# Ten weight splits go to POOL, and the second attention's first projection moves into the last two feed-forward batches

## The chip, the core and the metric

One NeuronCore of a Trainium2 chip runs the whole program: two transformer layers on eight sequences, in one launch. The metric is the device time of one execution in microseconds. The engines are PE (TensorE, the matmuls), DVE (VectorE), ACT (ScalarE), POOL (GpSimd) and SP (SyncE, which only issues DMAs here). Each runs its own instructions in order, and they wait for each other on semaphores.

## The reference

Eight batches of 256 tokens by 256 channels. Each layer normalises with a shift and scale from a modulation row, attends, adds with a gate, and does the same with a feed-forward part.

```python
mod = (silu(L0_c) @ L0_wmod).reshape(8, 6, 1, -1)      # sa, ca, ga, sb, cb, gb
h = layernorm(x) * (1 + ca) + sa
x = x + ga * attention0(h, w_qkv, w_out)     # 16 heads of 128
h = layernorm(x) * (1 + cb) + sb
x = x + gb * ffn0(h, lut, gate_idx, up_idx, down_idx)  # inner 688, weights lut[idx]
mod = (silu(L1_c) @ L1_wmod).reshape(8, 6, 1, -1)
h = layernorm(x) * (1 + ca) + sa
x = x + ga * diff_attention1(h, Wqkv, Wproj, lambdas)  # 16 heads, two maps of width 8 each, causal
h = layernorm(x) * (1 + cb) + sb
x = x + gb * moe1(h, gate_w, w1, w2)         # 8 experts, the best two
```

## The kernel before

Matmuls get their precision from two fp32r parts: every operand is kept as a high part (the value rounded) and a low part (the value minus the high part), and `three` multiplies high x high, high x low and low x high. Making the two parts is called a split.

The program runs in four stages, each over the eight batches: first attention, feed-forward, second attention, experts. The steps are numbered through, so input 16 is batch 0 of the second attention. Within a stage the order is written by hand for every engine: a loop over heads (`head_step(b, i)`) or over chunks of the inner width (`chunk(b, k)`, six of them), in which each engine works on head i, i-1, i-2 and so on at once. The first and last batch stand outside the loops.

*The first batch of the first attention* also loads and splits its weights. Twelve pieces of w_qkv (q, k, v times four groups of four heads), four of w_out (o) and six of the modulation weights ("0" and "1") come through `raw`, a ring of three slots, in the fixed order of `pieces`; SP loads piece n once piece n-3 has been used. A weight piece is used when ACT has rounded it into W and DVE has made the low part (`split`, L654 and L959). A modulation piece is used when PE has multiplied it (`modulation`, L1318). `late_pieces` says after which head each split stands. POOL in that time waits for DVE's statistics for its second `rstd_stage` (L465). At head 10 DVE turns the modulation sums into a table (`table`), at heads 12 and 13 it normalises the next batch.

*Feed-forward.* In chunk k PE multiplies gate and up (12 matmuls), and the down projection of an earlier chunk (6). In chunk 1 DVE takes the statistics of the next batch's input, which POOL has loaded into `x_early`, and in chunk 2 normalises it with POOL's rstd; PE transposes it in chunk 3, ACT applies the modulation in chunk 4 (`prep`), DVE splits it into `h` in chunk 5 (`prep_low`). Between, POOL splits weights of the later stages, one `job` a batch.

*Into the second attention.* With `h` of input 16, PE makes the narrow q and k (`narrow`, 2 x 12 matmuls), ACT and DVE split them into `qk`, SP writes the parts as rows to DRAM (`rows`, eight stores, L397 and L401) and loads them back in a stacked form, heads 0 to 7 first (`stack`, L417 and L419, half 0 and half 1). Stacked, one matmul does all three products of a split score. In the batch that is first, `narrow` stands behind the last feed-forward chunk, ahead of that chunk's last down projections. `score(0, 0)` (L1518) waits for half 0 and `exchange` writes a finished batch out and loads the next residual input.

Of the kernel before, what the change touches and what calls it, by code (L numbers as in the profile page):

```python
# [60 lines left out]
def program(nc, x_in, c_t, wmod0, wmod1, wqkv0, wout0, lut_b, ffn_idx, w_c, w_vp, lam_v, gatew, w_gu, w_d, out):  # L61
    ctx = ExitStack()
    with ctx:
# [111 lines left out]
        k_all = W[:, K0:K0 + 2048].rearrange("p (g n) -> p g n", g=4)  # L175
        q_all = [a.rearrange("p (g i n) -> p g i n", g=2, i=4) for a in (q_first, q_second)]
# [48 lines left out]
        raw_used = sem("raw_used")  # L225
        raw_hi = sem("raw_hi")
# [50 lines left out]
        splits = [x for x in pieces if x[0] not in "01"]  # L277
        mods = [x for x in pieces if x[0] in "01"]

# [72 lines left out]
        def narrow_ps(x, first=False):  # L352

            return bank[(5, 2)[x]] if first else tr_ps

        @block.sync
        def _(sp):
# [4 lines left out]
            for n, (kind, g) in enumerate(pieces):  # L362
                if n >= RING:
                    old = pieces[n - RING]
                    if old in mods:
                        sp.wait_ge(mod_ps, mods.index(old) + 1)
                    else:
                        sp.wait_ge(raw_used, splits.index(old) + 1)
# [84 lines left out]
        def _(pool):  # L453
# [29 lines left out]
            pool.wait_ge(small_in, 48)  # L483
            rstd_stage(1)
            pool.wait_ge(raw_used, len(splits))
# [154 lines left out]
        def _(act):  # L640
# [15 lines left out]
            def prep(s, tr_ps=tr_ps):  # L656
# [3 lines left out]
                for c in range(CC):  # L660
                    last = nc.scalar.activation(h_f[:, c, :], tr_ps[:, c * T:(c + 1) * T], ACT.Identity,  # L661
                                                bias=mod_now[:, c:c + 1], scale=mod_now[:, 2 + c:3 + c])
# [14 lines left out]

            split(("q", 0))
            prep(0)
            split(("k", 0))  # L680
            split(("v", 0))
            act.wait_ge(lam_ok, 1)
            nc.scalar.activation(lam_e[:, :], lam_e[:, :], ACT.Exp).then_inc(lam_exp, 1)
# [31 lines left out]
            nc.scalar.activation(warm[:, :], mhalf[:, 0:1], ACT.Exp)  # L715
            for i in range(H0):
                head_step(0, i, prev=False)
                for x in late_pieces.get(i, []):
                    if x not in mods:
                        split(x)  # L720
            with act.Fori(1, B) as b:
# [11 lines left out]
            def chunk(b, k, cur=True, prev=True):  # L733
                if k == 2 and prev:
                    finish(b + B - 1, ready=(down_done, b - 1, FK - 1))
                if k == 4 and cur:
                    prep(b + B + 1, bank[4])
# [12 lines left out]
            with act.Fori(1, B) as b:  # L750
                for k in range(FK):
                    chunk(b, k)
            def narrow(b, x, first=False):

                act.wait_ge(c_full, at(c_full, b, x))
# [956 lines left out]
```

## Time and profile before

| | |
|---|---|
| three runs | 1404.17, 1408.39, 1407.54 us, median 1407.54 |
| profiled execution | 1404.34 us, of which the span from first to last instruction is 1402.8 |
| PE busy | 1291.1 us (92%), 10052 matmuls |
| DVE busy | 1074.5 us (77%) |
| ACT busy | 797.2 us (57%) |
| POOL busy | 385.9 us (28%) |
| mean granted PE clock | 0.981 |

Busy shares are means over four stages that have different limits; what one change is worth is to be read in its own stage. Matmuls overlap in PE's pipeline, so their ends are modelled. Times within the program are microseconds from the span's first instruction.

### The profile page before, as it was taken

Reading aid. Unit: us, or ns where it says so; the run is one execution under the profiler, and the core shown is the slowest. Engines: PE = TensorE matmul, PEld = TensorE weight load, DVE = VectorE, ACT = ScalarE, POOL = GpSimd, SP = SyncE. Lnnn points to the kernel's source line nnn. Section 1 sums busy time; section 2 is a strip of 40 time slices with the busy share of each in tenths; the row PEclk is TensorE's granted clock in tenths of the full one; section 3 lists DMA queues with packets and bytes.
Section 4 is the critical chain, followed back from the end, with each engine's and each line's share of the span. In section 5 each row is a group of like instructions: output and inputs, shape, how many; then the busy total and the mean of one; then the engine's idle time right before and its main releaser. Section 6 shows DMA issues by size and latency. Waiting matters only on the chain.

```text
span 1402.8 us, 30623 instructions
## 1 busy us (share of the span) xinstructions
PE 1291.1 (92%) x10052; PEld 1229.4 (88%) x10052; DVE 1074.5 (77%) x2569; ACT 797.2 (57%) x2584; POOL 385.9 (28%) x305
## 2 busy tenths in 40 slices
PE   5989999999999999999799958899999987999997
PEld 5989999999999999999699958888888877999997
DVE  5777888788888879788555548999999974666665
ACT  4655555555555555555434348889899972333332
POOL 1002416052332506043344421333211223111211
PEclk9999999999999999999999979999999998999999
DMA  6410100000000100002232254444344500001001
GB/s 226 151 55 1 36 0 21 13 15 19 15 19 0 34 0 15 19 15 79 83 90 67 60 150 121 124 147 123 114 117 135 143 16 23 24 22 44 23 22 38
DMA packets 49324, 84.98 MB, mean 61 GB/s; under 512 B 4833, under 2 KB 23825, under 8 KB 49233
## 3 DMA queue, kind: packets, MB, share of 16 engines
q1 hardware_dynamic: 43648, 62.41, 15.0%
q0 software_dynamic: 5488, 22.01, 5.0%
q8 instruction: 24, 0.39, 0.1%
q14 instruction: 20, 0.16, 0.0%
q10 hardware_dynamic: 144, 0.02, 0.0%
HBM read 56.89 MB, written 30.15 MB: 62 GB/s over the span
## 4 chain that ended last, share of the span: by engine, by line
PE 53%; DVE 21%; ACT 13%; issue 8%; POOL 2%; DMA 2%; SPq 1%; DVEq 0%; ACTq 0%; POOLq 0%
PE bank L1327 45%; ACT pt_f L776 3%; ACT work L776 3%; DVE nmax L1134 3%; PE bank L1424 3%; ACT bank L701 2%; DVE work L1022 2%; DVE nmax L997 1%; DVE h L933 1%; DVE pt L1032 1%; ACT raw L785 1%; ACT h_f L661 1%; PE bank L1341 1%; DVE raw L1015 1%; PE bank L1537 1%
## 5 line engine op out<-in xcount | busy, mean ns | idle before, releaser
L1327 PE MATMUL bank<-h,W 128*128 128x256 f32 x3360 | 467.7, 290 | 20.7 <-DVE h L933 14.4
L1327 PEld LDWEIGHTS bank<-h,W 128*128 128x128 f32 x3360 | 426.7, 194 | 25.7 <-issue 23.2
L497 POOL TENSOR_TENSOR raw<-raw 128x660 f32<-128x660 f32 x105 | 173.1, 1649 | 284.5 <-DVE raw L1015 280.6
L696 ACT ACTIVATE ot<-bank 128x256 fp32r<-128x256 f32 x128 | 49.3, 385 | 201.6 <-PE bank L1327 201.6
L1134 DVE TENSOR_REDUCE nmax<-bank 128x2 f32<-128x256 f32 (+1 forms) x256 | 129.4, 548 | 18.7 <-PE bank L1523 18.6
L465 POOL TENSOR_TENSOR rstd<-ve,mhalf 128x2 f32<-128x2 f32 x33 | 24.3, 737 | 431.2 <-DVE ve L909 431.2
L701 ACT ACTIVATE bank<-bank,nmax 128x256 f32<-128x256 f32 x256 | 114.2, 446 | 35.4 <-DVE nmax L997 34.8
L1327 PE MATMUL bank<-qk 128*128 128x256 f32 x768 | 115.0, 286 | 15.2 <-DVE work L1022 15.2
L1327 PE MATMUL bank<-W,h 128*128 128x512 f32 (+1 forms) x480 | 124.6, 382 | 1.0 <-DVE xn L946 1.0
L776 ACT ACTIVATE work<-bank,nmax 128x128 f32<-128x128 f32 (+1 forms) x256 | 106.9, 466 | 28.3 <-DVE nmax L1134 28.2
L1327 PE MATMUL bank<-pt,W 128*128 128x256 f32 x816 | 119.8, 285 | 1.6 <-DVE pt L1262 1.6
L1327 PEld LDWEIGHTS bank<-qk 128*128 128x128 f32 x768 | 101.2, 192 | 19.6 <-issue 19.6
L1327 PE MATMUL bank<-pt,v 128*128 128x256 f32 x768 | 115.2, 286 | 2.8 <-DVE pt L1032 2.7
L1327 PE MATMUL bank<-ot,W 128*128 128x256 f32 x768 | 114.2, 285 | 3.1 <-DVE ot L1002 3.1
L823 ACT ACTIVATE work<-bank 128x256 f32<-128x256 f32 x88 | 33.8, 384 | 144.5 <-PE bank L1327 144.5
L776 ACT ACTIVATE pt_f<-bank,nmax 128x128 f32<-128x128 f32 (+1 forms) x256 | 106.0, 453 | 9.2 <-DVE nmax L1134 9.2
L1327 PEld LDWEIGHTS bank<-pt,W 128*128 128x128 f32 x816 | 107.0, 192 | 1.8 <-DVE pt L1262 1.8
L688 ACT ACTIVATE qk<-bank 128x512 fp32r<-128x512 f32 x128 | 76.7, 600 | 53.2 <-PE bank L1327 53.2
L1327 PEld LDWEIGHTS bank<-pt,v 128*128 128x128 f32 x768 | 100.9, 191 | 6.9 <-issue 4.6
L1327 PEld LDWEIGHTS bank<-ot,W 128*128 128x128 f32 x768 | 101.1, 192 | 4.0 <-DVE ot L1002 4.0
L989 DVE TENSOR_TENSOR qk<-bank,qk 128x512 fp32r<-128x512 f32 x128 | 87.6, 685 | 12.7 <-ACT qk L688 12.6
L1250 DVE TENSOR_TENSOR work<-work,bank 128x256 f32<-128x256 f32 x88 | 37.0, 421 | 75.5 <-ACT work L823 75.2
(179 smaller groups left out, 2768.0 us busy)
## 6 DMA issues: line engine op xcount, KB each, us to landing
stack_rows<-qk SPq DMA_DIRECT2D x64, 256.0 KB, 3.0
W<-stack_rows SPq DMA_DIRECT2D x16, 512.0 KB, 4.2
spare<-x_steps POOLq DMA_DIRECT2D x25, 256.0 KB, 3.1
raw<-wqkv SPq DMA_DIRECT2D x12, 512.0 KB, 4.3
x_steps<-xn SPq DMA_DIRECT2D x24, 256.0 KB, 2.2
x_cur<-x_steps SPq DMA_DIRECT2D x24, 256.0 KB, 3.0
v<-stack_rows SPq DMA_DIRECT2D x32, 128.0 KB, 4.4
W<-stack_rows SPq DMA_DIRECT2D x32, 128.0 KB, 4.7
```

What stands on the lines that cost most here:

```text
L497: nc.gpsimd.tensor_tensor(decoded, decoded, entries(j), ALU.add).then_inc(pchain, 1)
L688: nc.scalar.activation(qk[:, i % 2, 0].rearrange("p m n -> p (m n)"), bank[i % 2][:, :], ACT.Copy).then_inc(qk_hi, 1)
L696: nc.scalar.activation(ot[:, n % 4, 0, :], bank[4][:, 0:T], ACT.Copy).then_inc(o_hi, 1)
L701: last = nc.scalar.activation(bank[2][:, t * T:(t + 1) * T], bank[2][:, t * T:(t + 1) * T], ACT.Exp, bias=nmax[:, n % 2, t:t + 1], accum_o ...
L776: last = nc.scalar.activation(pc(i)[:, m, t * P:t * P + keys], scores(i, t)[:, m * keys:(m + 1) * keys], ACT.Exp, bias=nmax1[:, i % 4, t, ...
L823: nc.scalar.activation(sg[:, k % 2, :], bank[k % 3][:, 0:T], ACT.Silu).then_inc(eg_silu, 1)
L989: nc.vector.tensor_tensor(qk[:, i % 2, 1].rearrange("p m n -> p (m n)"), bank[i % 2][:, :], qk[:, i % 2, 0].rearrange("p m n -> p (m n)"). ...
L1022: nc.vector.tensor_tensor(probs[:, n % 2], bank[2][:, :].rearrange("p (t n) -> p t n", t=TT), repeat(rden[:, n % 2, :], 2, T), ALU.mult).t ...
L1134: last = nc.vector.tensor_reduce(nmax1[:, i % 4, t, :], scores(i, t)[:, 0:2 * keys].rearrange("p (m n) -> p m n", m=2), AX, ALU.max, negat ...
L1250: nc.vector.tensor_tensor(gated(k), sg[:, k % 2, :], bank[k % 3][:, T:2 * T], ALU.mult).then_inc(eg_up, 1)
L1327: ins = nc.tensor.matmul(ps, w(j, wp), m(j, mp), start=(first and j == 0 and a == 0), stop=(last and j == n - 1 and a == 2), **kw)
L1424: last = nc.tensor.transpose(bank[3][:, k * T + q * P:k * T + (q + 1) * P], probs[:, n % 2, q, k * P:(k + 1) * P], ident[:, :])
```

## The change

Ten of the sixteen weight pieces, all of w_out and groups 1 to 3 of k and v, are split by POOL with a cast and a subtraction; ACT and DVE keep the four q pieces, k0 and v0. Small constants and the table load of ACT's exponential change places. And for input 16 the statistics and the normalisation stand in chunks 4 and 5 of feed-forward batch 6, the transposes, `prep` and `prep_low` in chunks 0 and 1 of batch 7, and `narrow` in its chunks 2 to 4. Its split `h` gets a place of its own, `h_early`, which is the second half of the stacked k; so SP's second half of the stack waits for the values, which read it last (`v1_full`).

```diff
+        h_early = W[:, K0 + 1024:K0 + 2048].rearrange("p (a c n) -> p a c n", a=2, c=CC)
...
-        splits = [x for x in pieces if x[0] not in "01"]
+        on_pool = [x for x in pieces if x[0] == "o" or x[0] in "kv" and x[1] > 0]
+        splits = [x for x in pieces if x[0] not in "01" and x not in on_pool]
...
-            return bank[(5, 2)[x]] if first else tr_ps
+            return bank[(5, 4)[x]] if first else tr_ps
...
-            with sp.Fori(B, 2 * B - 1) as s:
+            with sp.Fori(B, 2 * B - 2) as s:
                 exchange(s, x_steps[s + B])
                 stored(s)
             rows(0, first=True)
+            exchange(2 * B - 2, x_steps[3 * B - 2])
             stack(0, 0, first=True)
+            stored(2 * B - 2)
             sp.wait_ge(stack_in[0], at(stack_in[0], 0, 5 * 16 - 1))
+            sp.sem_inc(sp_carrier, 1)
+            sp.wait_ge(v1_full, at(v1_full, 0))
             sp.sem_inc(sp_carrier, 1)
             stack(0, 1, first=True)
...
+            def split(x):
+
+                n, m = pieces.index(x), on_pool.index(x)
+                pool.wait_ge(raw_in[n % RING], 16 * (n // RING + 1))
+                nc.gpsimd.tensor_copy(wa(x, 0), slot(n)).then_inc(pool_hi, 1)
+                pool.wait_ge(pool_hi, m + 1)
+                nc.gpsimd.tensor_tensor(wa(x, 1), slot(n), wa(x, 0).bitcast(F32), ALU.subtract).then_inc(pool_used, 1)
+
+            for x in on_pool[:-1]:
+                split(x)
             rstd_stage(1)
+            split(on_pool[-1])
...
             dve.wait_ge(x_first, 16)
             moments(0, x_cur)
             prep_apply(0, x_cur)
+            split(("q", 0))
             shifts()
             modulation(0)
-            split(("q", 0))
+            split(("k", 0))
             prep_low(0)
-            split(("k", 0))
             split(("v", 0))
...
+                if k == 1 and final:
+                    prep_low(b + B + 1, dst=h_early)
+                if k in (3, 4) and final:
+                    narrow(0, k - 3, first=True)
...
+                if k == 4 and ahead:
+                    dve.wait_ge(early_in, at(early_in, b + 1, 15))
+                    dve.sem_inc(carrier, 1)
+                    dve.sem_inc(mod_cp, 1)
+                    moments(b + B + 2, x_early)
+                if k == 5 and ahead:
+                    prep_apply(b + B + 2, x_early, xn_early)
...
-                if k == 3 and cur:
+                if k == (0 if final else 3) and cur:
                     prep(b + B + 1, xn_early, bank[4])
+                if k in (2, 3) and final:
+                    narrow(0, k - 2, first=True, h=h_early)
...
-            values(0)
+            values(0, h_early)
```

Three places in the instruction order show it. The first is POOL's start, before, from the loads of the small tensors to the first loop:

```order
L465 TENSOR_TENSOR rstd<-ve,mhalf 128x2
L481 DMA x_steps<-x_in 32x16384
L482 DMA x_steps<-x_in 16x8192
L465 TENSOR_TENSOR rstd<-ve,mhalf 128x2
L489 DMA raw<-ffn_idx 128x660
```

Now, as far as the third piece (k1, v1, o0; L500 is the cast, L502 the subtraction, L476 the rstd):

```order
L476 TENSOR_TENSOR rstd<-ve,mhalf 128x2
L492 DMA x_steps<-x_in 32x16384
L493 DMA x_steps<-x_in 16x8192
L500 CAST W<-raw 128x2x512
L502 TENSOR_TENSOR W<-raw,W 128x2x512
L500 CAST W<-raw 128x2x512
L502 TENSOR_TENSOR W<-raw,W 128x2x512
L500 CAST W<-raw 128x1024
L502 TENSOR_TENSOR W<-raw,W 128x1024
```

Eighteen new instructions stand between the two rstd, and the tenth piece stands behind the second.

The second is PE at the end of the feed-forward loop, before. The loop holds batches 1 to 7; the 24 matmuls are the two narrow products, the row with `W,h` is the values, the last ones the first scores:

```order
L1481 COMPARE_AND_BRANCH
L1327 MATMUL bank<-h,W 128x256 x24
L1327 MATMUL bank<-pt,W 128x256 x12
L1350 MATMUL bank<-ident,y_t 128x128 x4
L1327 MATMUL bank<-W,h 128x256 x12
L1518 MATMUL bank<-W,v 128x256 x2
```

And now, where batch 7 stands behind the loop (`bank<-W` are the products with h_early, which lies in W):

```order
L1375 MATMUL bank<-h,W 128x256 x12
L1375 MATMUL bank<-pt,W 128x256 x6
L1389 MATMUL bank<-ident,spare 128x128 x4
L1375 MATMUL bank<-h,W 128x256 x12
L1375 MATMUL bank<-pt,W 128x256 x6
L1375 MATMUL bank<-h,W 128x256 x12
L1375 MATMUL bank<-W 128x256 x12
L1375 MATMUL bank<-h,W 128x256 x12
L1398 MATMUL bank<-ident,y_t 128x128 x4
L1375 MATMUL bank<-W 128x256 x12
L1375 MATMUL bank<-pt,W 128x256 x12
L1375 MATMUL bank<-h,W 128x256 x12
```

The transposes of input 16 have moved behind the first products of the batch, and the narrow products behind those of chunks 2 and 3; 18 matmuls of the down projection and the last transposes follow without them.

The third is SP after the feed-forward loop, before (rows out, then both halves of the stack, then the exchange of batch 15):

```order
L397 DMA stack_rows<-qk 16x8x512 x2
L401 DMA stack_rows<-qk 16x8x512 x2
L397 DMA stack_rows<-qk 16x8x512 x2
L401 DMA stack_rows<-qk 16x8x512 x2
L417 DMA W<-stack_rows 128x2x512
L419 DMA v<-stack_rows 32x2x512 x4
L417 DMA W<-stack_rows 128x2x512
```

Now:

```order
L404 DMA stack_rows<-qk 16x8x512 x2
L408 DMA stack_rows<-qk 16x8x512 x2
L404 DMA stack_rows<-qk 16x8x512 x2
L408 DMA stack_rows<-qk 16x8x512 x2
L385 DMA x_steps<-xn 128x2x256
L386 DMA x_cur<-x_steps 128x2x256
L424 DMA W<-stack_rows 128x2x512
L426 DMA v<-stack_rows 32x2x512 x4
L424 DMA W<-stack_rows 128x2x512
```

The exchange of batch 14, which was the loop's last round, now stands between the rows and the stack.

## Rows read from the trace of the kernel before

**Rows 1.** Stretches: length, busy of PE, PEld, DVE, ACT, POOL; granted clock, DMA.

```profile
31.36:83.90 52.54, 51.92 (x419) 50.28 (x417) 41.66 (x77) 32.11 (x73) 0.00 (x0) 1.00 0.42 133
...
97.81:108.33 10.52, 10.24 (x67) 9.35 (x67) 6.85 (x14) 4.43 (x11) 0.00 (x0) 0.84 0.01 4
```

**Rows 2.** Waits, 14 to 110 us: total us, times, longest.

```profile
POOL rstd L465 <- DVE ve L909: 75.8, 1, 75.8
...
PE bank L1318 <- DMA raw<-wmod: 0.6, 1, 0.6
```

**Rows 3.** Timeline, heads 0 and 1: start, us, instruction [idle before].

```profile
16.82 1.23 DVE L959 SCALAR_TENSOR_TENSOR W<-raw,W 128x1024 fp32r<-128x1024 f32 x1 [1.03 <-ACT W L654]
...
18.59 2.53 PE L1327 MATMUL bank<-W,h 128*128 128x512 f32 x6
...
27.28 1.40 PE L1327 MATMUL bank<-qk 128*128 128x256 f32 x6 [2.58 <-DVE work L1022]
```

**Rows 4.** Timeline, heads 8 to 13: q3's split, two scores of PE.

```profile
68.28 1.22 DVE L959 SCALAR_TENSOR_TENSOR W<-raw,W 128x1024 fp32r<-128x1024 f32 x1
...
86.04 0.95 PE L1327 MATMUL bank<-qk 128*128 128x256 f32 x6 [2.14 <-DVE work L1022]
...
97.81 0.95 PE L1327 MATMUL bank<-qk 128*128 128x256 f32 x6 [2.10 <-DVE work L1022]
```

**Rows 5.** DVE by shape, 15 to 92 us, POOL idle: busy, mean ns.

```profile
L959 DVE SCALAR_TENSOR_TENSOR W<-raw,W 128x1024 fp32r<-128x1024 f32 x14 | 17.1, 1223 | 1.5 <-ACT W L654 1.3
L989 DVE TENSOR_TENSOR qk<-bank,qk 128x512 fp32r<-128x512 f32 x13 | 8.9, 688 | 4.4 <-ACT qk L688 4.2
```

**Rows 6.** Timeline, feed-forward batches 6 and 7 and the first score.

```profile
785.49 0.76 POOL L568 DMA_DIRECT2D spare<-x_steps  x1 [1.07 <-DVE spare L918]
...
790.02 1.35 POOL L533 TENSOR_TENSOR W<-raw,W 128x512 fp32r<-128x512 f32 x1
...
791.08 0.58 DVE L931 CAST h<-h_f 128x512 fp32r<-128x512 f32 x1 [0.86 <-PE bank L1327]
...
792.52 1.69 PE L1327 MATMUL bank<-h,W 128*128 128x256 f32 x12 [0.87 <-DVE h L933]
...
796.92 3.04 PE L1327 MATMUL bank<-h,W 128*128 128x256 f32 x24
...
800.55 0.66 PE L1341 MATMUL bank<-ident,spare 128*128 128x128 f32 x4
...
807.68 3.10 PE L1327 MATMUL bank<-h,W 128*128 128x256 f32 x24 [0.73 <-DVE h L933]
...
810.07 1.26 SPq L397 DMA_DIRECT2D stack_rows<-qk  x2
...
814.86 1.70 PE L1327 MATMUL bank<-W,h 128*128 128x256 f32 x12 [1.05 <-DVE xn L946]
...
826.26 0.80 PE L1518 MATMUL bank<-W,v 128*128 128x256 f32 x2 [9.70 <-DMA v<-stack_rows]
```

**Rows 7.** Busy us by stretch, as group 1, ahead of and in the first scores.

```profile
822.00:826.00 4.00, 0.00 (x0) 0.00 (x0) 0.00 (x0) 0.00 (x0) 0.00 (x0) 0.50 0.78 224
826.00:830.00 4.00, 3.69 (x16) 3.41 (x17) 1.91 (x7) 0.99 (x5) 0.00 (x0) 0.54 0.55 138
```

**Rows 8.** POOL by shape, whole program: its splits in the feed-forward stage.

```profile
L533 POOL TENSOR_TENSOR W<-raw,W 128x512 fp32r<-128x512 f32 x20 | 26.5, 1324 | 1.7
...
L532 POOL CAST W<-raw 128x512 fp32r<-128x512 f32 x20 | 12.3, 613 | 13.0 <-DMA raw<-w_d 11.9
```

**Rows 9.** DMA issues of the program: count, KB each, median us to landing.

```profile
spare<-x_steps POOLq DMA_DIRECT2D x25, 256.0 KB, 3.1
raw<-wqkv SPq DMA_DIRECT2D x12, 512.0 KB, 4.3
```

**Rows 10.** DVE by shape, 120 to 660 us, POOL decoding beside it.

```profile
L989 DVE TENSOR_TENSOR qk<-bank,qk 128x512 fp32r<-128x512 f32 x108 | 73.9, 684 | 6.0 <-ACT qk L688 6.0
...
L953 DVE COPY x_cur<-x_next 128x512 f32<-128x512 f32 x7 | 10.0, 1430 | 0.2
```

**Rows 11.** Timeline of DVE: the same copy where POOL runs nothing.

```profile
684.13 0.45 DVE L953 COPY x_cur<-x_next 128x512 f32<-128x512 f32 x1
```

More of the change, by code:

```diff
@@ L749, in _ @@
                 chunk(0, k, prev=False)
-            with act.Fori(1, B) as b:
+            with act.Fori(1, B - 1) as b:
                 for k in range(FK):
                     chunk(b, k)
-            def narrow(b, x, first=False):
-                act.wait_ge(c_full, at(c_full, b, x))
-                if not first and x == 0:
-                    act.wait_ge(rows_out, at(rows_out, b - 1, 8 * 16 - 1))
-                nc.scalar.activation(qk[:, 0, x].rearrange("p m n -> p (m n)"), narrow_ps(x, first)[:, :], ACT.Copy
-                                     ).then_inc(c_hi, 1)
-            chunk(B, 0, cur=False)
-            narrow(0, 0, first=True)
-            narrow(0, 1, first=True)
-            for k in range(1, 3):
+            for k in range(FK):
+                chunk(B - 1, k, final=True)
+            for k in range(3):
                 chunk(B, k, cur=False)
@@ L1050, in _ @@
                 for x in late_pieces.get(i, []):
-                    if x not in mods:
+                    if x in splits:
                         split(x)
+                if i == 5:
+                    constants()
+                if i == 7:
+                    lam_end()
                 if i == 10:
@@ L1457, in down, with narrow, chunk @@
                 last.then_inc(down_done, 1)
-            def chunk(b, k, cur=True, prev=True):
+            def narrow(b, x, first=False, h=h):
+                if x == 0:
+                    pe.wait_ge(h_ok, at(h_ok, b + 2 * B))
+                elif not first:
+                    pe.wait_ge(c_ok, at(c_ok, b, 0))
+                for m in range(2):
+                    last = three(narrow_ps(x, first)[:, m * T:(m + 1) * T], lambda j, a: WC[:, a, 2 * m + x, j, :],
+                                 lambda j, a: h[:, a, j, :], CC)
+                last.then_inc(c_full, 1)
+            def chunk(b, k, cur=True, prev=True, final=False):
                 if cur:
@@ L1480, in _, with values @@
                 chunk(0, k, prev=False)
-            with pe.Fori(1, B) as b:
+            with pe.Fori(1, B - 1) as b:
                 for k in range(FK):
                     chunk(b, k)
-            def narrow(b, x, first=False):
-                if x == 0:
-                    pe.wait_ge(h_ok, at(h_ok, b + 2 * B))
-                elif not first:
-                    pe.wait_ge(c_ok, at(c_ok, b, 0))
-                for m in range(2):
-                    last = three(narrow_ps(x, first)[:, m * T:(m + 1) * T], lambda j, a: WC[:, a, 2 * m + x, j, :],
-                                 lambda j, a: h[:, a, j, :], CC)
-                last.then_inc(c_full, 1)
             pe.wait_ge(wc_ok, 2)
-            narrow(0, 0, first=True)
-            narrow(0, 1, first=True)
+            for k in range(FK):
+                chunk(B - 1, k, final=True)
             for k in range(4):
                 chunk(B, k, cur=False)
-            def values(b):
+            def values(b, h=h):
                 for t in range(TT):
```

105 lines of the change are left out of this document (62 added, 43 removed).

## The prediction

> **What bounds the kernel now.** I read the busy time by stretch first, then the waits, then the timeline around the two places that the change touches.
>
> *First batch of the first attention.* The reader is to see in [rows 1] that the chain of waits, which is full of DVE lines here, misleads. Between 31.36 and 83.90 us PE is busy for 51.92 of 52.54 us at granted clock 1.00: it is PE that sets the pace, and DVE with its weight splits runs just fast enough. The only hole there is a 0.6 us wait for a modulation piece [rows 2]. PE's real losses are three waits for DVE, 2.58, 2.14 and 2.10 us long [rows 3, 4], and a stretch after the third at granted clock 0.84 [rows 1], which I cut where batch 1's first products start, at 108.33. The levels are 1.2 and 2.4 GHz, so that stretch lost 0.16 x 10.52 = 1.7 us of full speed. So the 10 splits moved off DVE (1.22 us each, 12.2 us, [rows 5]) and ACT are worth their time only near those holes.
>
> *Between feed-forward and second attention.* In [rows 6] PE ends the last feed-forward work and the values at 814.86 + 1.70 = 816.56 and then does nothing until 826.26, 9.70 us, because the first scores need the stacked rows: narrow products (807.68, two of 12 matmuls), split by ACT and DVE, eight stores, the first half loaded back. The granted clock has dropped to half by then [rows 7].
>
> **The change part by part: first batch.** *POOL's price.* One piece is 1024 columns, twice the rows of [rows 8]: cast 2 x 0.61, subtraction 2 x 1.32, about 3.9 us; ten pieces 39 us. POOL sits idle for 75.8 us there, until its second rstd [rows 2]. The ring still has three slots, so the question is whether a piece comes late. The tightest are v3 and o2: v3's load waits for DVE's third q split (68.28 + 1.22 = 69.5 us [rows 4]), lands 4.3 us later [rows 9], is split by about 78; o2 follows at about 82. Head 12, which needs them, multiplies after 86.04 [rows 4]. The tenth piece waits behind the second rstd and ends near 96, while batch 1 begins at 108. So POOL's time costs nothing while this 4 us cover lasts; beyond it each microsecond is PE's.
>
> *Start.* q0 and k0 are split before h is ready, so the first products come earlier. But the values behind them need v0's split, whose load still waits for the first modulation: it ends at 16.82 + 1.23 = 18.05, and values started at 18.59 [rows 3]. q1's split stays on DVE ahead of the first maximum, and the wait at 27.28 stays. Gain 0.35 us. Moving the exponential table load and the constants (they go to heads 5 to 7, where DVE has slack) is part of that.
>
> *The modulation hole.* Its piece was loaded late because k2's split was late; POOL does k2 earlier. Gain 0.6.
>
> *Heads 10 to 13.* At 86.04 PE waited 2.14 us: DVE had done one split and the modulation table. Without the split (1.2) about 0.95 stays. At 97.81 it waited 2.10 us: DVE had done o2's split, statistics, o3's split. Two splits less, 2.4 us, closes it. Gain 1.2 + 2.1 = 3.3. Without that wait I expect the clock not to fall, 1.5 of the 1.7 us.
>
> *Sharing with POOL.* The trace has no split on POOL beside DVE in this stage, so I bound it. Operations that read PSUM are the bulk: the q/k low part takes 688 ns with POOL idle [rows 5] and 684 ns in the batches where POOL decodes [rows 10], so nothing. A copy from SBUF to SBUF takes 1430 ns beside POOL [rows 10] and 0.45 us without [rows 11]. So the remaining three splits, the constants, the table and the normalisation can each lose from 0 to one POOL instruction, 2.6 us. Most fall where DVE has slack against PE; I take 1.0 us, at 0 to 8.
>
> The rule that speaks against this change is in the Trainium skill, SBUF — State Buffer, section "Who interferes with whom": a DVE instruction with two SBUF inputs and a GpSimd instruction that reads SBUF block each other for the whole instruction. The copy's two durations above have this direction, though a copy has one input; no run here shows the two-input form in this stage.
>
> Sum of this part: 0.35 + 0.6 + 3.3 + 1.5 - 1.0 = 4.75 us saved; bounds -2 (8 lost) and +6 (nothing lost).
>
> **The change part by part: stage boundary.** *Batch 6.* Statistics of input 16 now stand ahead of the h split that opens batch 7. Its load is issued at 785.49 and lands 3.1 us later in the median [rows 6, 9], so it is there by about 789; DVE comes to it at 791.08 - 0.86 = 790.22, since it sat idle for 0.86 us ahead of the h split. The statistics cost about 1.3 us (an estimate from their pieces in the batches before), so h is 0.35 to 0.5 us late, and so is the matmul at 792.52. POOL, which makes the rstd, ends its job at 790.02 + 1.35 = 791.37, so the normalised input is there at about 794, when PE's first products of batch 7 end. Nothing queues behind it.
>
> *Batch 7 on PE.* The four transposes (0.66, [rows 6]) come after the first products, the narrow products after the third and fourth chunk. Chunk 2 began at 796.92 and ends 1.52 later; plus 0.35 and 0.66 this is 799.45, the first narrow product's start. Its h is ready at about 798.4, a cover of 1 us. It ends at 801.0; then chunk 3 (1.6) and the residual's four transposes (0.6), and the second ends at 804.7 instead of 807.68 + 3.10 = 810.78.
>
> *Rows and stack.* Before, the first scores came 826.26 - 810.78 = 15.5 us after the second product. SP was the pace: eight issues of 0.63 us from 810.07 on [rows 6]. Four of them now go out ahead of the second product, which takes 1.3 us off. SP also has the exchange of batch 14 (two issues, 1.2 us) before the stack, but waits there for the last rows to land anyway. 804.7 + 14.2 = 818.9, so 7.35 us gained.
>
> *What is late next.* PE loses the narrow products as cover for the last gate values, 0.4 us, and has 0.35 from above: its values end at about 817, 2 us before the stack. So PE's own work is the floor: at most 9.3 us. The second half of the stack now waits for the values too, but they end before the first half has landed. With the idle time at 2 us rather than 9.70 the scores should not start at the lower clock; 822 to 830 us had 0.50 and 0.54 [rows 7], worth (1 - 0.54) x 4 = 1.8 us of PE, of which half lies on the chain: 0.8, bounds 0 and 2.
>
> Sum of this part: 7.35 + 0.8 = 8.15, bounds 3 and 11.
>
> **Total.** 4.75 + 8.15 = 12.9 us. The profiled execution took 1404.34 us, 1.54 more than its span. 1404.34 - 12.9 = 1391.4; against the median of the runs shown (1407.54) the same sum gives 1394.6. I forecast 1393, half way, and place the rivals' times likewise.
>
> **Rivals.**
> 1. *The boundary gains, the first batch doesn't.* PE had only about 7 us of holes; if POOL's instructions hold DVE at the table and the constants, they stay. For it: the copy at 1430 ns. Against it: PSUM operations unharmed. Saved 8 to 9: 1396 to 1399.
> 2. *The first batch gains, the boundary doesn't.* The stack's loads take as long as before, but SP now puts 512 KB of exchange between the rows and the stack, and if h for the narrow product is later than its 1 us cover PE stands still inside batch 7. For it: the order of SP's queue. Against it: PE's own work ends 2 us before the stack, so that much standing still is free. Saved 3 to 7, the smaller numbers where h is late: 1399 to 1403.
> 3. *Slower: the port.* POOL runs 20 new instructions of 1.2 to 2.6 us, 39 us in all, and DVE can be held once by each. DVE's instructions between SBUF and SBUF in the batch are some eighteen, many in linked chains (table, constants). At the worst all 39 us are PE's wait. It decides against the change from 12.9 us plus what the holes gave back, some 17 us of holding on the path, seven full subtractions. Its time then is 1410 to 1432. Against it: DVE has slack against PE in most heads. The skill's rule named above would be its mechanism.
> 4. *More:* the whole 9.3 us floor and the clock of the first eight second-attention heads as well: saved 17 to 20, 1386 to 1389.
>
> **How the numbers follow.** The likeliest, both parts as summed (saved 9 to 17), gets 0.62; rival 1 0.12, rival 2 0.13, rival 3 0.05, rival 4 0.08. The time is the first's, 1393, own range 1389 to 1397. For 8 in 10 I take 1387 to 1400, which leaves out most of rivals 2 and 3. A difference under 0.3%, 4.2 us, is about what the measurement can't tell from none (the three runs span 4.2 us). Faster is the first, rivals 1 and 4 and half of rival 2, 0.88; same is the other half and a little of rival 3, 0.08; slower 0.04.
>
> **What would show it.** Right: the waits of PE for DVE near 86 and 98 shrunk to 1 us and none, granted clock 1.00 there, batch 1's first products near 103.5 rather than 108.3; PE's idle time before the first score 2 to 3 us, that score about 12 us earlier in the span. Wrong: DVE splits or table instructions of 2 us and more beside POOL; PE waiting for a POOL subtraction; PE waiting for h inside batch 7; the first score still 9 us after the values, for a DMA.

## The result, and the profile of the changed kernel

| | before | changed |
|---|---|---|
| median | 1404.36 us (6 runs, 1401.15 to 1408.39) | 1393.2 us (6 runs, 1390.13 to 1395.17) |
| profiled execution | 1404.34 us, span 1402.8 | 1390.95 us, span 1389.4 |

The ratio is 0.9912, 95% interval 0.9896 to 0.9927; two later comparisons gave 0.9889 [0.987, 0.9908] and 0.9901 [0.9884, 0.9918]. So the medians differ by 11 to 15 us.

The span's 13.4 us are read off the times at which the same product starts. Batch 1's first product came 4.51 us earlier (108.33 to 103.82); at feed-forward batch 6 it was 5.03 (777.23 to 772.20). The first score came 12.62 earlier (826.26 to 813.64), so the boundary gave 7.59. The last 0.8 lie behind the score. The two starts of the kernel before, and batch 6 of the changed one (start, us, instruction, in brackets idle time before it):

```profile
108.33 1.69 PE L1327 MATMUL bank<-h,W 128*128 128x256 f32 x12 [0.28 <-DVE h L933]
...
777.23 1.70 PE L1327 MATMUL bank<-h,W 128*128 128x256 f32 x12 [0.85 <-DVE h L933]
```

```profile
772.20 1.69 PE L1375 MATMUL bank<-h,W 128*128 128x256 f32 x12 [0.86 <-DVE h L960]
```

The timeline of the changed kernel's first heads, against [rows 3]:

```profile
18.19 1.66 PE L1375 MATMUL bank<-W,h 128*128 128x512 f32 x6 [0.60 <-DVE W L986]
...
20.37 2.42 POOL L502 TENSOR_TENSOR W<-raw,W 128x1024 fp32r<-128x1024 f32 x1
...
21.46 2.40 DVE L986 SCALAR_TENSOR_TENSOR W<-raw,W 128x1024 fp32r<-128x1024 f32 x1 [0.25 <-ACT W L678]
...
27.19 1.14 PE L1375 MATMUL bank<-qk 128*128 128x256 f32 x6 [3.77 <-DVE work L1054]
```

DVE's split of q1, 1.22 us in [rows 5], takes 2.40 where POOL's subtraction runs: that one ends at 22.79, and 1.07 later the split ends. PE waits longer than before (3.77 against 2.58) and starts its scores at the same time.

The table and the start of batch 1, in the same columns, against [rows 4]:

```profile
77.97 2.41 POOL L502 TENSOR_TENSOR W<-raw,W 128x1024 fp32r<-128x1024 f32 x1
...
79.33 0.20 DVE L901 COPY mod<-bank 128x48 f32<-128x48 f32 x1
...
79.56 0.87 DVE L903 TENSOR_SCALAR mod<-mod 128x48 f32<-128x48 f32 x1
...
80.46 0.20 DVE L906 TENSOR_SCALAR work<-mod 128x64 f32<-128x64 f32 x1
...
85.10 0.95 PE L1375 MATMUL bank<-qk 128*128 128x256 f32 x6 [1.69 <-DVE work L1054]
...
103.82 1.69 PE L1375 MATMUL bank<-h,W 128*128 128x256 f32 x12 [0.28 <-DVE h L960]
```

The copies from PSUM take 0.20 beside POOL; the table's first operation from SBUF to SBUF stands until POOL's subtraction ends at 80.38. The wait near 86 is 1.69 instead of 2.14, the one near 98 is gone, and what had a granted clock of 0.84 in [rows 1] runs at 1.00 (length, busy time of PE, PEld, DVE, ACT, POOL, clock, DMA):

```profile
97.81:103.82 6.01, 5.73 (x49) 5.53 (x48) 4.02 (x9) 3.54 (x10) 0.00 (x0) 1.00 0.18 52
```

POOL itself was never late. Its longest waits up to 106 us (total, times, longest) are for the pieces' loads:

```profile
POOL W L500 <- DMA raw<-wqkv: 31.0, 6, 7.9
```

The timeline at the boundary, against [rows 6]:

```profile
787.76 1.67 PE L1375 MATMUL bank<-h,W 128*128 128x256 f32 x12 [1.07 <-issue]
...
794.02 1.60 PE L1375 MATMUL bank<-W 128*128 128x256 f32 x12
...
797.25 1.68 PE L1375 MATMUL bank<-W 128*128 128x256 f32 x12
...
799.66 1.16 SPq L404 DMA_DIRECT2D stack_rows<-qk  x2
...
806.60 3.04 SPq L426 DMA_DIRECT2D v<-stack_rows  x4
...
809.63 2.93 PE L1375 MATMUL bank<-W 128*128 128x256 f32 x12 [1.03 <-DVE xn L973]
...
813.64 0.51 PE L1570 MATMUL bank<-W,v 128*128 128x256 f32 x2 [1.08 <-DMA v<-stack_rows]
```

The narrow products (794.02, 797.25) stand among the feed-forward chunks; PE's idle time before the first score is 1.08 instead of 9.70. The values at 809.63 take 2.93: the granted clock is 0.68 from 808 to 812. The first scores run at 1.00 (0.57 in the four us behind 826.26 in the kernel before), then the clock falls:

```profile
813.64:817.64 4.00, 2.79 (x19) 2.38 (x20) 2.81 (x10) 1.72 (x8) 0.56 (x1) 1.00 0.72 193
```

```profile
820.00:824.00 4.00, 3.31 (x15) 3.02 (x15) 3.96 (x11) 2.74 (x14) 2.07 (x3) 0.50 0.29 77
```

### The profile page after: what moved, and what is told of

The parts are those of the page before. It is cut to its first block, busy times and chain, and to the rows that moved or that the text cites. A ratio compares the mean times of both kernels' runs of the same rounds, so it can differ in the third digit from the quotient of the medians.

```text
span 1389.4 us, 30555 instructions
## 1 busy us (share of the span) xinstructions
PE 1287.2 (93%) x10052; PEld 1226.4 (88%) x10052; DVE 1068.2 (77%) x2558; ACT 788.3 (57%) x2574; POOL 420.1 (30%) x325
## 4 chain that ended last, share of the span: by engine, by line
PE 53%; DVE 19%; ACT 12%; issue 9%; DMA 2%; POOL 2%; SPq 1%; DVEq 0%; ACTq 0%; POOLq 0%
PE bank L1375 45%; ACT pt_f L803 3%; ACT work L803 3%; PE bank L1473 3%; DVE nmax L1182 3%; ACT bank L725 2%; DVE work L1054 1%; DVE nmax L1029 1%; ACT raw L812 1%; DVE h L960 1%; DVE pt L1064 1%; DMA stack_rows<-qk 1%; DMA v<-stack_rows 1%; ACT h_f L685 1%; PE bank L1389 1%
## 5 line engine op out<-in xcount | busy, mean ns | idle before, releaser
L476 POOL TENSOR_TENSOR rstd<-ve,mhalf 128x2 f32<-128x2 f32 x33 | 23.7, 717 | 350.4 <-DVE ve L936 350.4
L1375 PE MATMUL bank<-qk 128*128 128x256 f32 x768 | 114.9, 285 | 14.2 <-DVE work L1054 14.1
L1375 PE MATMUL bank<-W,h 128*128 128x512 f32 (+1 forms) x468 | 120.9, 379 | 0.6 <-DVE W L986 0.6
```

The lines of the kernel that those rows point to most:

```text
L476: nc.gpsimd.tensor_tensor(rstd[:, :], ve[:, :], mhalf[:, 0:TT], ALU.pow).then_inc(rstd_ok, 1)
L1375: ins = nc.tensor.matmul(ps, w(j, wp), m(j, mp), start=(first and j == 0 and a == 0), stop=(last and j == n - 1 and a == 2), **kw)
```

## The experiments

Kernels run together share the chip and the runs of the kernel before. Times behind "at" are from the profiled execution.

**1. The first batch's part alone.** The kernel before with POOL's splits and the moved constants. Against the changed kernel this takes out, on DVE (and likewise on the other engines):

```diff
-            for k in range(FK):
-                chunk(B - 2, k, ahead=True)
-            for k in range(FK):
-                chunk(B - 1, k, final=True)
```

> The kernel before with the first batch's part alone (POOL's ten splits, the moved constants); the boundary stays as it was. Theory (the two parts are independent and add up): batch 1's first products at 103.8 us instead of 108.33, everything behind them 4.5 us earlier, the first score of the second attention near 821.7 with 9.7 us of idle time before it, as before. Saved in all: 4.5 to 5, so about 0.34% less time. Rival (the first batch's gain is given back where the next stage waits for a load or for POOL's decoding): first score still near 826, nothing saved.

Measured: 1399.43 against 1405.26, ratio 0.9958 [0.9944, 0.9972]. Batch 1 starts at 103.07, feed-forward batch 6 at 771.98, 5.25 earlier than before, and the first score finds its old wait:

```profile
821.10 0.80 PE L1550 MATMUL bank<-W,v 128*128 128x256 f32 x2 [9.78 <-DMA v<-stack_rows]
```

That is 5.26 at batch 1, more than the 4.5 expected. It arrives whole at the boundary and is not given back there.

**2. The boundary's part alone.** Against the changed kernel (the constants and the order of the first splits go back too):

```diff
-        on_pool = [x for x in pieces if x[0] == "o" or x[0] in "kv" and x[1] > 0]
-        splits = [x for x in pieces if x[0] not in "01" and x not in on_pool]
+        splits = [x for x in pieces if x[0] not in "01"]
```

> The kernel before with the boundary's part alone (statistics in batch 6, transposes and narrow products in batch 7, the split input in its own place); the first batch stays as it was. Theory (parts add up): batch 1's first products at 108.3 as before, feed-forward batch 6 at 777.2 as before, first score of the second attention 7.6 to 7.9 us earlier than 826.26, so near 818.5, and 0.7 us more by its clock: saved 8.3 to 8.6, 0.6% less time. Rival (the changed kernel's boundary gained because its phase against POOL and the loads had moved by 5 us): 5 saved or less, first score at 821 or later.

Measured: 1397.35, ratio 0.9952 [0.9935, 0.997], so 4 to 9 us saved (7.9 by the medians); the expected 8.3 to 8.6 lie inside. In the trace feed-forward batch 6 starts at 777.34, 0.11 later than before, and the score comes 7.43 earlier:

```profile
818.83 0.51 PE L1538 MATMUL bank<-W,v 128*128 128x256 f32 x2 [1.17 <-DMA v<-stack_rows]
```

The 7.5 do not depend on the first batch. The two ratios are 0.42% and 0.48% below 1, together 0.90%, against 0.88 to 1.1% for the whole change: the parts add up as far as the intervals can tell, and in the traces (5.25 and 7.43 against 12.62).

This run has the old first batch, and it shows how much that varies. Its two waits of PE, 2.14 and 2.10 long in [rows 4], were 2.14 and 1.12. And the lower clock stands behind the first of them, where the kernel before had 1.00 behind a wait as long. The four us behind that wait, before and in this run:

```profile
86.04:90.04 4.00, 4.00 (x28) 3.69 (x29) 3.24 (x6) 2.38 (x8) 0.00 (x0) 1.00 0.00 0
```

```profile
87.65:91.65 4.00, 4.00 (x17) 3.77 (x18) 3.24 (x5) 1.91 (x6) 0.00 (x0) 0.57 0.00 0
```

So the length of a wait alone doesn't decide on the clock behind it.

**3. POOL and DVE kept apart.** POOL's subtraction of a k piece waits for DVE's split of the q piece of its group, and the linked half of the table stands behind head 14.

```diff
                 pool.wait_ge(pool_hi, m + 1)
+                if x[0] == "k":
+                    pool.wait_ge(raw_used, splits.index(("q", x[1])) + 1)
...
                 link(nc.vector.tensor_copy(mod[:, 3 * B:4 * B, :], src[:, 1, :, 6:12]))
+            def table_end():
...
+                if i == 14:
+                    table_end()
```

> The changed kernel with POOL and DVE kept apart at three places: POOL's subtraction of a k piece waits for DVE's split of the q piece of the same group, and the linked half of the modulation table stands behind head 14 instead of head 10, when POOL has done its last piece. Theory (a DVE operation on SBUF alone can't begin beside POOL's subtraction until that ends): q1's and q2's splits take 1.22 us again instead of 2.40 and 3.08, the scores at 27.19 come at 26.0 with a wait near 2.6 instead of 3.77, the wait of 1.69 at 85.10 goes, batch 1's first products come at 101.0 instead of 103.82; saved 2.5 to 3 us beside the changed kernel, so about 15.5 to 16 against the kernel before. Rival (the longer wait at 27.19 only shows that PE came there earlier, and the 1.69 is DVE's own row of work): 27.19 and 103.82 within 0.3 of where they are, saved 11 to 13.

Measured: the waits did what the theory says. The timeline:

```profile
21.35 1.23 DVE L991 SCALAR_TENSOR_TENSOR W<-raw,W 128x1024 fp32r<-128x1024 f32 x1 [0.26 <-ACT W L680]
...
22.72 2.35 POOL L504 TENSOR_TENSOR W<-raw,W 128x1024 fp32r<-128x1024 f32 x1 [2.34 <-DVE W L991]
...
25.89 0.95 PE L1382 MATMUL bank<-qk 128*128 128x256 f32 x6 [2.57 <-DVE work L1059]
...
101.79 1.70 PE L1382 MATMUL bank<-h,W 128*128 128x256 f32 x12 [0.37 <-DVE h L965]
```

The split takes 1.23, the scores come 1.3 earlier, the wait at 85 is gone, batch 1 starts 2.0 earlier (0.8 short of what was expected: POOL, being later, let a modulation piece come late, and PE waited 0.79 for it at 33). The time was 1389.9, ratio 0.9893 [0.9867, 0.9919], 15.4 saved, near the 15.5 to 16 expected; the profiled execution took 1394.29, the longest of the five. The wait at 85 went with more than the hold: the table's linked half moved too, which is DVE's own work and worth 1.01 (experiment 6). More under 7.

**4. Only the last four pieces on POOL.**

```diff
-        on_pool = [x for x in pieces if x[0] == "o" or x[0] in "kv" and x[1] > 0]
+        on_pool = [("k", 3), ("v", 3), ("o", 2), ("o", 3)]
```

> The changed kernel with only the last four pieces (k3, v3, o2, o3) on POOL; the other six are split by ACT and DVE again. Theory (a moved split is worth its time only near PE's holes, and POOL's first pieces do harm at the start): no split of DVE stands beside POOL before 60 us, so the scores at 27.19 come near 26.1 (1.1 gained); the 0.6 us wait for the modulation piece comes back; the constants at heads 5 to 7 may now cost up to 1; the waits near 85 and 95 are as in the changed kernel (1.7 and none). Batch 1's first products at 103.3, at most 104.5; saved 12 to 13.5 against the kernel before. Rival (every split moved earns about the same, 0.45 us): 2.7 of the 4.5 us are lost, batch 1's first products at 106.5, saved 10 to 11.

Measured: 1396.28, ratio 0.9938 [0.9916, 0.996]; batch 1 at 107.11. The theory fell: 3.3 us of the changed kernel's gain are lost at batch 1. The timeline at the table:

```profile
79.72 2.41 POOL L502 TENSOR_TENSOR W<-raw,W 128x1024 fp32r<-128x1024 f32 x1
...
80.27 1.91 DVE L903 TENSOR_SCALAR mod<-mod 128x48 f32<-128x48 f32 x1
...
86.85 0.95 PE L1375 MATMUL bank<-qk 128*128 128x256 f32 x6 [2.49 <-DVE work L1054]
```

The rival doesn't hold either, since the loss is not spread evenly. Between the scores at 27 and this wait there are four small waits of PE, 1.2 us in all (0.25 and 0.16 for DVE, 0.65 and 0.15 for modulation pieces; the 0.65 is the old hole of [rows 2], expected to come back). POOL's subtraction now begins only 0.55 ahead of the table's first linked operation, which is held 1.91 instead of 0.87, and PE's wait is 0.8 longer; the changed kernel has one of 0.23 that is gone here. That is 1.8 more of waits. PE's busy time on this way is 0.46 shorter, since the changed kernel's granted clock is 0.72 and 0.85 from 26 to 34 and here it is 1.00. Behind the wait the clock is 0.57 for 4 us (in the changed kernel 1.00), and the way to batch 1 takes 1.54 longer. With 0.43 at the start that is the 3.3. So the six pieces' own waits, apart from the known hole, are 0.56, and the changed kernel has 0.23 of that kind. Most of the loss is when POOL's subtraction meets the table, and the clock behind that. Run 11 had a wait of 1.94 there with 1.00 behind it, so how much of the clock's part repeats is open.

**5. POOL's subtraction done twice.** The second writes the same values again.

```diff
-                pool.wait_ge(pool_hi, m + 1)
+                pool.wait_ge(pool_hi, 2 * m + 1)
+                nc.gpsimd.tensor_tensor(wa(x, 1), slot(n), wa(x, 0).bitcast(F32), ALU.subtract).then_inc(pool_hi, 1)
+                pool.wait_ge(pool_hi, 2 * m + 2)
```

> The changed kernel in which POOL does each of its ten subtractions twice, the second writing the same values again: 24 us more work on POOL, of which 31 us were waits for the pieces' loads. Theory (POOL's own time is free here, its price is that DVE operations on SBUF alone stand still until the subtraction beside them ends): at the table DVE's linked operation that took 0.87 takes about 2.5 to 3.3, the wait of 1.69 at 85.10 grows to 3 to 4.2, and a split of DVE that meets POOL takes up to 4 us; batch 1's first products 2 to 6 us later than 103.82. Rival A (POOL is late, so PE waits for a piece): a wait of PE for a POOL subtraction appears. Rival B (nothing is held, the long splits were something else): 103.8 and no time lost.

Measured: 1403.81, ratio 0.9987 [0.9975, 1.0]: nearly the whole gain is gone. Batch 1 starts at 114.02, 10.2 later than in the changed kernel, above the 2 to 6 expected. Rival B is out. Rival A is right in part: 1.68 of the 10.2 is PE standing still until POOL has done its third piece (o0), which in the changed kernel was done at 37.61, 3.5 ahead of its use. The profile names no releaser there, but PE's first product with w_out begins 0.10 after POOL's second subtraction ends, and the kernel makes it wait for that piece. The timeline, at the start, at o0 and at the table:

```profile
22.55 1.27 DVE L988 SCALAR_TENSOR_TENSOR W<-raw,W 128x1024 fp32r<-128x1024 f32 x1 [0.25 <-ACT W L680]
...
22.81 3.25 POOL L504 TENSOR_TENSOR W<-raw,W 128x1024 fp32r<-128x1024 f32 x1
...
39.32 2.36 POOL L504 TENSOR_TENSOR W<-raw,W 128x1024 fp32r<-128x1024 f32 x1
...
41.78 0.95 PE L1377 MATMUL bank<-ot,W 128*128 128x256 f32 x6 [1.68 <-issue]
...
83.43 2.32 DVE L910 TENSOR_TENSOR mod<-mod,work 128x64 f32<-128x64 f32 x1
...
85.74 2.34 POOL L504 TENSOR_TENSOR W<-raw,W 128x1024 fp32r<-128x1024 f32 x1
85.78 2.35 DVE L911 TENSOR_SCALAR mod<-mod 128x64 f32<-128x64 f32 x1
...
91.84 1.62 PE L1377 MATMUL bank<-qk 128*128 128x256 f32 x6 [6.18 <-DVE work L1056]
```

The hold goes both ways. At 22.55 DVE began first, and POOL's subtraction took 3.25 instead of 2.4. In the table each operation waits for the one before it, so POOL gets in between: two operations of 0.23 and 0.20 us took 2.32 and 2.35. PE stood still for 6.18, and its clock was 0.50 from 88 to 96. Of the 10.2, the wait at the table is 4.5 more than in the changed kernel, and the way from there to batch 1, with that clock, 3.5. Here is the price that the changed kernel escapes: POOL's work is hidden from PE only as long as it comes in time and doesn't lie beside a row of linked DVE operations that PE waits for.

**6. The last two pieces back on ACT and DVE.** POOL's eight pieces then all stand ahead of its second rstd.

```diff
-        on_pool = [x for x in pieces if x[0] == "o" or x[0] in "kv" and x[1] > 0]
+        on_pool = [x for x in pieces if x in (("o", 0), ("o", 1)) or x[0] in "kv" and x[1] > 0]
...
-            for x in on_pool[:-1]:
+            for x in on_pool:
                 split(x)
             rstd_stage(1)
-            split(on_pool[-1])
```

> The changed kernel with the last two pieces (o2, o3) split by ACT and DVE again, as before; POOL keeps the other eight. Theory (the second wait, near 95 to 98, is the two splits and the statistics on DVE, and the lower clock behind it follows from that wait): no POOL work beside the table, so the wait of 1.69 at 85.10 becomes 0.95 as the prediction had it; a wait of 1.5 to 2.1 is back near 95 to 97; the granted clock in the 8 us behind it falls to 0.8 or less; batch 1's first products at 105 to 107. Rival (the lower clock comes by chance): the wait is back, the clock stays 1.00, and batch 1's first products come near 104.8.

Measured: 1393.81, ratio 0.9915 [0.9897, 0.9932], 3.2 above the changed kernel's median of 1390.57 on the same chip. The timeline, and the stretch behind the second wait:

```profile
82.94 0.95 PE L1374 MATMUL bank<-qk 128*128 128x256 f32 x6 [1.01 <-DVE work L1053]
...
94.70 1.62 PE L1374 MATMUL bank<-qk 128*128 128x256 f32 x6 [2.09 <-DVE work L1053]
```

```profile
94.70:105.13 10.43, 10.15 (x67) 9.60 (x67) 6.87 (x14) 4.21 (x11) 0.00 (x0) 0.84 0.01 2
```

Without POOL beside the table the first wait is 1.01, the prediction's 0.95. With two splits back on DVE the second wait is back (2.09, before 2.10), and so is the clock of 0.84 over a stretch as long as in [rows 1]. That is the theory; batch 1 at 105.13 is at the lower end of what it gave. For the waits this shows the cause. For the clock it is one trace more: behind a wait of 2.1 us it was lower three times (here, in [rows 1] and in experiment 2) and 1.00 once (behind 86.04 in the kernel before).

**7, 8, 10 and 11. Kept apart, and the changed kernel beside it.** Runs 7 and 10 are one kernel, that of run 3 with a modulation product one head later on PE; 8 and 11 are the changed kernel unchanged.

```diff
-                for x in late_pieces.get(i, []):
-                    if x in mods:
+                for x in [("0", 1)] * (i == 4) + late_pieces.get(i, []):
+                    if x in mods and (i, x) != (3, ("0", 1)):
```

> The version of the third run (POOL and DVE kept apart) with the product of the second modulation piece one head later on PE, since it waited 0.79 there for its load. Theory: that wait goes, batch 1's first products 0.8 earlier than the 101.79 of the third run where the clock is the same; 1389 in all, 3 to 4 under the changed kernel. Rival (the wait moves to the next modulation piece, whose slot is freed later): 101.8 and the same time as the third run, 1390.

> The changed kernel itself beside the others on the same chip, to compare it with the version that keeps POOL and DVE apart, and to see which granted clocks repeat. If the lower clock after PE's sparse stretches (26 to 34, 674 to 686, 820 to 832) is fixed by the program, the same windows show the same values within 0.02; if it is partly chance, they move, and with them the span by 1 to 2 us while the waits stay. Saved against the kernel before: 11 to 13.

> The seventh run's kernel once more (POOL and DVE kept apart, modulation product later), beside the changed kernel on one chip, because the trace had its batch 1 start 2.9 us earlier than the changed kernel's while the medians of five were equal. Theory (the 2.9 us are kept): its median 2 to 3 us under the changed kernel's. Rival (they are kept only where the granted clock happens to be the same, and its changes from execution to execution hide them): medians within 1 us, spans of both scattered over 3 us.

> The changed kernel beside the tenth run. Theory: 2 to 3 us above the tenth run's median. Rival: within 1 us of it. In its profile the granted clock near 26 to 34 is 0.72 and 0.85 and the values near 18.2 take 1.65 a third time if these follow from the program; if they don't, they differ from the two profiles before.

Measured: kept apart 1390.66, ratio 0.9889 [0.9871, 0.9908], and 1390.24, ratio 0.9896 [0.9879, 0.9912]; the changed kernel beside them 1390.57 and 1391.77. Run 7 was to be 3 to 4 under the changed kernel and is level with it; run 10 is 1.5 under run 11, between its theory (2 to 3) and its rival (within 1). Run 8's saving, 14.8, is above the 11 to 13 expected. Taking all executions of each, run 3 and the first result too, though they are from several chips, the median is 1390.4 kept apart (14) and 1391.4 changed (15), and each scatters over 5 to 6 us. So that keeping them apart is faster as a whole is not shown.

In the traces its batch 1 starts at 101.79, 101.25 and 101.73, the changed kernel's at 103.82, 104.15 and 104.56: 2.6 earlier in the mean. At feed-forward batch 6 it is 1.9, at the first score 1.65, over the whole span 0.6 (means of three each). The waits on this way are alike; the granted clock isn't: the third run's was 0.78 and 0.88 from 660 to 670, where the first profile of the changed kernel has 1.00. Whether this is all of the loss stays open.

With the modulation product later, the wait of 0.79 went, and 0.53 came back at 35.38 as a wait for DVE.

The changed kernel's third profile (run 11) starts otherwise than the first:

```profile
18.04 2.93 PE L1375 MATMUL bank<-W,h 128*128 128x512 f32 x6 [0.57 <-DVE W L986]
...
22.59 1.27 DVE L986 SCALAR_TENSOR_TENSOR W<-raw,W 128x1024 fp32r<-128x1024 f32 x1 [0.26 <-ACT W L678]
...
27.38 0.95 PE L1375 MATMUL bank<-qk 128*128 128x256 f32 x6 [1.93 <-DVE work L1054]
```

The values take 2.93 instead of 1.66, q1's split then begins 0.19 before POOL's subtraction ends and is hardly held, and the scores start at about the same time. Run 8 had repeated the first profile (1.65, clock 0.73 and 0.84 at 26 to 34); run 11 has 1.00 there. So the early clock doesn't follow from the program alone. Of the other two windows, 674 to 686 reads 0.72 in all three profiles, 820 to 832 0.59, 0.58 and 0.65.

**9. Half of the exchange.**

```diff
-            exchange(2 * B - 2, x_steps[3 * B - 2])
+            sp.wait_ge(x_moved, at(x_moved, 2 * B - 2))
+            sp.sem_inc(sp_carrier, 1)
+            sp.dma_start(x_steps[3 * B - 2], x_out[:, :, :]).then_inc(x_store, 16)
+            sp.dma_start(x_cur[0:8, :, :], x_steps[2 * B - 1][0:8]).then_inc(x_load, 16)
```

> The changed kernel in which the load of the exchange between the rows and the stack brings 8 of 128 partitions (the last feed-forward batch's residual input is left stale for the others), so that half of the exchange's 512 KB is gone. Theory (the exchange slows the rows' landing and SP's stack issues; together it costs the boundary about 2 us against the kernel before): the rows land 0.4 to 0.8 earlier, the four stack issues that took 3.04 take 1.9 to 2.5, and the first score comes 0.7 to 1.5 earlier after the second narrow product's ACT split than the 14.7 to 15.6 seen so far, unless the values end later. Rival (the stack's loads take what they take, whatever lies ahead): 14.7 to 15.6 again.

Measured: 1392.1, ratio 0.9909 [0.9892, 0.9925], no better than the changed kernel beside it (1391.77). The timeline:

```profile
800.89 1.16 SPq L404 DMA_DIRECT2D stack_rows<-qk  x2
...
807.93 3.23 SPq L426 DMA_DIRECT2D v<-stack_rows  x4
...
815.00 0.79 PE L1573 MATMUL bank<-W,v 128*128 128x256 f32 x2 [1.61 <-DMA v<-stack_rows]
```

From the start of ACT's second narrow split, 0.69 ahead of the store at 800.89, to the score it is 14.8 us; in the three profiles of the changed kernel 14.7, 15.6 and 15.0. The stack's issues are no shorter. The rival is right for the load; the store wasn't tried. Nor was another transfer that now falls there: POOL's load of a residual input (256 KB). Before and changed:

```profile
812.52 0.76 POOL L601 DMA_DIRECT2D spare<-x_steps  x1 [8.98 <-PE bank L1327]
```

```profile
807.31 0.76 POOL L625 DMA_DIRECT2D spare<-x_steps  x1 [15.23 <-PE bank L1375]
```

Before, it goes out 7.6 ahead of the stack's four issues, which take 1.87 (1.86 in run 1, with the old order too). In all eleven traces of the new order it goes out 0.2 to 1.0 behind the start of the four, and they take 2.15 to 3.70. No run separates the two.

## Why the prediction was right, point by point

The total, 12.9 us, held: 13.4 in the profiled pair, 11 to 15 in the medians. The first batch was put at 4.75 and gave 4.51, the boundary at 7.35 and gave 7.59. That 1393.2 came so near to 1393 is luck: the forecast lay half way between two values of the time before, and over six runs that time is 1404.36, so that this comparison saved 11.2. Nor were all terms behind the sums right; several misses cancel.

**Start, 0.35: 0.09.** PE's first products do come 1.2 earlier, but the scores start at 27.19 instead of 27.28, and at 27.3 and 27.4 in the other two profiles. Where the values run quickly, q1's split meets POOL's subtraction and PE waits 3.77; where they run slowly, the split is hardly held and there is no gain. Experiment 3 shows quick values without the meeting: 25.89, a gain of 1.4. So the start held more than the prediction gave it, and the hold took it back.

**The modulation hole, 0.6: right.** No such wait in the first profile; in run 11 0.35 for an earlier modulation piece. In experiment 4 it is back, with 0.65.

**The wait at 86, 1.2 gained: 0.45.** The step "without the split about 0.95 stays" was right as far as DVE's own work goes (1.01 in experiment 6). What failed is that the table was not beside POOL in my account of this term; it was, and 0.67 of the rest is its hold.

**The wait at 98, 2.1, and the clock, 1.5: right in this pair.** From 85.10 to 103.82 it is 18.72 us, before from 86.04 to 108.33 it was 22.29; the 3.57 are the wait of 2.10 and some 1.5 of clock. Experiment 6 brings both back with two splits. Experiment 2's old first batch takes 21.28 for this way, so there it would have been 2.6; that the clock stayed up because the wait went is not shown.

**Sharing with POOL, −1.0 within 0 to 8: right in mechanism, half the size.** DVE's operations that read PSUM are untouched; splits and linked table operations between SBUF and SBUF wait for the end of POOL's instruction. In the first profile that cost about 2.0: 1.3 at the start (by experiment 3) and 0.67 at the table. In run 11 it was 0.9, nearly all at the table. That the sum of the first batch came out is in part luck: the start was worth 1.0 more than the 0.35, and the hold 1.0 more than the 1.0. Not all operations within SBUF are held: the reciprocal of two columns in each head takes 0.17 beside a subtraction as without one, in all 28 places in the first batches of ten traces in which it lies wholly within one. One of them, in the changed kernel:

```profile
93.42 2.41 POOL L502 TENSOR_TENSOR W<-raw,W 128x1024 fp32r<-128x1024 f32 x1
...
93.83 0.17 DVE L1052 RECIPROCAL rden<-den 128x2 f32<-128x2 f32 x1 [0.76 <-ACT bank L725]
```

In experiment 5, where POOL does more, the hold at the table and the clock behind it cost 8.0 us more than in the changed kernel, as much as the upper bound. Rival 3's mechanism is therefore real; its condition isn't met, because only a few of the operations that are held lie beside POOL, and PE waits for fewer still.

**"Worth their time only near those holes": incomplete.** Experiment 4 put six pieces back and lost 3.3 at batch 1. The waits away from the known hole are only 0.56 of that. What the reasoning left out is that the pieces moved also set when POOL's other subtractions run, and so what they meet.

**POOL's price, 3.9 a piece: 3.5.** The cast took 1.04, the subtraction 2.40; never late, as the four us of cover had it. The tightest piece named was v3 or o2; o0 had 3.5 us, and twice the subtractions used that up (experiment 5).

**Boundary.** `h` of batch 7 was 0.27 late (0.35 to 0.5 predicted). Moved onto the time of the changed kernel (5.03 earlier), the second narrow product should have ended at 799.7 and ended at 798.9; the four transposes ahead of each product hide partly behind it. From there to the score 14.2 were put down, and it took 14.7. "SP was the pace" was half right: the last pair of row issues (814.15, 2.48 long in the kernel before) was not SP's 0.63 each. From the second product's end to the end of the row issues it is 3.38 now, 5.85 before, so 2.5 gained instead of the 1.3. Against that, the stack begins 3.9 behind the rows instead of 3.1, and its four issues take 3.04 instead of 1.87. The misses nearly cancel. That rival 2's exchange is the cause is not shown (experiment 9); POOL's load is as near. The idle time of 2 to 3 us was 1.08, 2.01 and 1.77.

**The clock behind the first score, 0.8: the size came, the reason is not shown.** "With the idle time at 2 us the scores should not start at the lower clock" held in two of three profiles: the first score takes 0.51 and 0.50 there, in run 11 0.80 as before. But the values ahead of it already take 2.93, and behind the first scores the clock falls all the same, to 0.50 from 820 to 828. From the score to the span's end the first profile has 0.8 less than before, the changed kernel's other two 1.4 and 0.6 less; the third run, kept apart, has 1.5 more.

## What to carry to other kernels

That POOL has time to spare does not make work on it free: look for each DVE operation that stays within SBUF beside it, above all rows of linked ones, and put one of the two elsewhere. Moving some of the work also moves the rest: with four pieces on POOL instead of ten, the same table operation was held 1.9 us instead of 0.9. A wait of PE for a chain through DRAM can be closed from its head: the narrow products moved 7 to 9 us ahead were worth 7.5 with and without the first batch's part.

## What was not expected of the hardware

Where there is a hold, it is exclusive and goes by who began: DVE's split 2.40 and 3.08 behind POOL, POOL's subtraction 3.25 behind DVE. The Trainium skill says so in SBUF — State Buffer, section "Who interferes with whom": the first gets the shared pair for the whole instruction and the other blocks fully. These rows agree, for the two-input split as for the one-input operation on the table (0.20 alone, 1.91 beside POOL in experiment 4).

The row of the granted clock shows 1.00 from 14 to 18 us while PE's 12 products take 2.93 there (1.69 where batch 1 starts), so at the start the column doesn't tell PE's speed; only the durations do:

```profile
14.00:18.00 4.00, 2.93 (x12) 2.63 (x12) 1.70 (x2) 1.43 (x2) 1.06 (x2) 1.00 1.01 372
```

When PE becomes quick differs between executions of one kernel (values of 1.66, 1.65 and 2.93 us), and so do some of the places of the lower clock. A gain of 2.6 us at batch 1 is plain in three traces; in the medians of all executions 1.0 is left, within their scatter.
